# Router softmax ended in front of the first rope, ones rows filled in pieces between search steps, block 0's copy in front of block 1's normalisation

**Trace summary.** The page is one execution under the profiler, slowest core; times in us unless marked ns, Lnnn a source line. Parts: engine busy times, 40 slices in busy tenths (PEclk is TensorE's granted clock), DMA queues, the critical chain, the costliest instruction groups (busy, mean ns, idle before and its releaser), DMA issues. The chain is left out here.

```text
span 1337.6 us, 24443 instructions
## 1 busy us (share of the span) xinstructions
PE 1217.0 (91%) x7334; PEld 718.3 (54%) x7334; DVE 1020.2 (76%) x1290; ACT 759.2 (57%) x1392; POOL 524.9 (39%) x528
## 2 busy tenths in 40 slices
PE   6787499999999999999999999988899999999997
PEld 5655233333333333333333333326698899899887
DVE  6499878888888888888888888814667557656852
ACT  6445127877777777777778787872413322411320
POOL 3522276666676666400000000003443554355443
PEclk9899659999999999999999999998999999999999
DMA  9245722223122312210112011007723533453322
GB/s 267 54 166 212 227 67 60 78 77 91 57 75 79 89 56 76 68 56 25 44 45 56 25 44 45 1 1 225 225 25 108 117 74 83 119 99 55 108 33 32
DMA packets 113802, 115.04 MB, mean 86 GB/s; under 512 B 39890, under 2 KB 87773, under 8 KB 113761
## 3 DMA queue, kind: packets, MB, share of 16 engines
q1 hardware_dynamic: 90672, 92.86, 23.0%
q0 software_dynamic: 23088, 21.66, 8.7%
HBM read 67.00 MB, written 68.44 MB: 101 GB/s over the span
## 5 line engine op out<-in xcount | busy, mean ns | idle before, releaser
L1139 DVE TENSOR_REDUCE mx<-psum 128x1 f32<-128x1024 f32 x512 | 606.4, 1221 | 74.7 <-PE psum L989 74.1
L1119 ACT ACTIVATE pt<-psum 128x512 f32<-128x512 f32 x1024 | 535.9, 602 | 134.4 <-PE psum L976 131.2
L989 PE MATMUL psum<-kst,qst 48*128 48x512 f32 x1024 | 405.6, 477 | 16.1 <-DVE mx L1139 14.3
L976 PE MATMUL psum<-qst,kst 50*128 50x512 f32 x1024 | 383.9, 453 | 34.3 <-ACT pt L1119 19.8
L976 PEld LDWEIGHTS psum<-qst,kst 50*128 50x128 f32 x1024 | 170.0, 186 | 324.1 <-ACT pt L1119 296.9
L947 POOL DMA_INDIRECT slot_rows<-stage,where x256 | 251.0, 981 | 102.5 <-issue 69.1
L1004 PE MATMUL psum<-pt,vgr 128*17 128x512 f32 x2048 | 273.8, 607 | 0.7 <-ACT pt L1119 0.7
L989 PEld LDWEIGHTS psum<-kst,qst 48*128 48x128 f32 x1024 | 171.9, 191 | 49.3 <-DVE mx L1139 36.1
L1321 POOL COPY turn<-heads 128x256 f32 (+1 forms) x32 | 18.2, 576 | 368.1 <-PEq L1402 349.3
L1445 PE MATMUL psum<-w_high,h_high 128*128 128x256 f32 x512 | 145.0, 283 | 0.0
L1445 PE MATMUL psum<-w_high,h_low 128*128 128x256 f32 x512 | 144.2, 282 | 0.0
(11 more groups left out here) (139 smaller groups left out, 1243.5 us busy)
## 6 DMA issues: line engine op xcount, KB each, us to landing
w<-in_W SPq DMA_DIRECT2D x16, 1024.0 KB, 6.5
qst<-q_parts SPq DMA_DIRECT2D x192, 64.0 KB
kst<-k_parts SPq DMA_DIRECT2D x192, 64.0 KB
rows<-slot_rows SPq DMA_DIRECT2D x8, 1060.0 KB, 5.7
q_parts<-parts SPq DMA_DIRECT2D x16, 512.0 KB, 3.0
k_parts<-parts SPq DMA_DIRECT2D x16, 512.0 KB, 2.8
vgr<-values SPq DMA_DIRECT2D x16, 272.0 KB, 3.0
stage<-xrow POOLq DMA_DIRECT2D x32, 132.5 KB, 2.6
```

The costliest lines, as they stand in the source:

```text
L976: pe.matmul(ps[:, TB + BANK[("tile", u * HG + n)], :], kst[rows, par, j % HP, kt // 4, kt % 4 * P:(kt % 4 + 1) * P], qst[rows, par, half, ...
L989: last = pe.matmul(ps[:, SB + 2 * (slot_of(s) % 2) + half, :], qst[rows, par, qt // 4, j % HP, qt % 4 * P:(qt % 4 + 1) * P], kst[rows, par ...
L1119: act.activation(pt[:, u % 2, j, :], ps[:, TB + BANK[("tile", u * HG + n)], :], ACT.Exp, scale=SCALE).then_inc(exp_done, 1)
L1139: dve.tensor_reduce(mx[:, qt // 4, j, qt % 4:qt % 4 + 1], ps[:, SB + 2 * (slot_of(s) % 2):SB + 2 * (slot_of(s) % 2) + 2, :] .rearrange("p ...
```

**Old kernel.**

| what | value |
|---|---|
| median of 3 runs | 1337.84 us (1337.75 to 1339.88) |
| the profiled execution | 1339.19 us, span 1337.6 us |
| TensorE busy over the span | 1217.0 us (91%) |
| VectorE busy | 1020.2 us (76%) |
| ScalarE busy | 759.2 us (57%) |
| GpSimd busy | 524.9 us (39%) |
| first `turn` on TensorE starts | 11.24 us |
| last `value_rows` ends on TensorE | 52.35 us |
| first projection starts | 54.76 us |
| VectorE busy from 68 to 172 us | 97.32 of 104.00 us |

**Computes.**

```python
xn = layernorm(x)                                  # (4, 1024, 256)
# attention, 16 heads of 16
q, k, v = split(xn @ Wq + bq), split(xn @ Wk + bk), split(xn @ Wv + bv)
q, k = rope(q), rope(k)
inter = softmax(q @ k.T / sqrt(256)) @ v
attn = inter @ Wo + bo
# experts: each of 8 takes its 1024 best tokens of 4096
scores = softmax(xn.reshape(4096, 256) @ Wr)       # (4096, 8)
G, idx = top_k(scores.T, 1024)
h = gelu(einsum(xn[idx], W1) + b1)
ffn = zeros.at[idx].add(G * (einsum(h, W2) + b2))
return x + attn + ffn
```

**Change tried.** In program order of each engine:

- Load queue: block 1 of x is issued ahead of the identity, which has a semaphore of its own. The transposes and the cast of the identity wait for that one; `value_rows` and the first `values` wait for the weights.
- ScalarE: `turned(0)` stands in front of `roots(1)` and `normalise(1)`; both `weights` stand in front of `turned(5)`.
- TensorE: `turn(1)` stands behind `value_rows(0)`. The transposes of the probabilities stand behind the projections of both r = 0 and r = 1.
- VectorE: `probabilities()` stands in front of the first rope, no longer inside it.
- GpSimd: the load of the bit table is issued at block 2. The two fills of ones rows (32x4096 each) are gone from between the `x_low` of blocks 4 to 6 and are done in eight pieces (32x1024), one behind each of the first eight candidates of the search. Both `w_low` come right behind `x_low(5)`.

```diff
+    FILLS = 2 * HG
+    s_ident = sem("s_ident")
-    NW = 6
+    NW = 5
 # sync
             load_x(0)
-            sp.dma_start(keep.ident[:, :], a["c_ident"]).then_inc(s_w, 16)
             load_x(1)
+            sp.dma_start(keep.ident[:, :], a["c_ident"]).then_inc(s_ident, 16)
...
-            sp.wait_ge(s_ones, HP)
+            sp.wait_ge(s_ones, FILLS)
 # gpsimd
-            pool.dma_start(bits_i[:, 0:BITS, :], a["c_bits"].partition_broadcast(P)).then_inc(s_bits, 16)
...
-            def fill(hp):
-                pool.memset(stacks.kst[hp * ROWS + ROWS // 2:(hp + 1) * ROWS, :, :, :, :].bitcast(F32), 1.0).then_inc(s_ones, 1)
-            pool.wait_ge(s_w, 16 * NW)
+            pool.wait_ge(s_ident, 16)
-            pool.wait_ge(s_bits, 16)
             for n in range(NBLK):
+                if n == 2:
+                    pool.dma_start(bits_i[:, 0:BITS, :], a["c_bits"].partition_broadcast(P)).then_inc(s_bits, 16)
                 x_low(n)
-                if n >= NBLK // 2 and n < NBLK // 2 + HP:
-                    pool.wait_ge(s_xlow, n + 1)
-                    fill(n - NBLK // 2)
-                    pool.wait_ge(s_ones, n - NBLK // 2 + 1)
-                if n >= NBLK - 2:
-                    w_low(n - (NBLK - 2))
+                if n == NBLK - 3:
+                    for q in range(2):
+                        w_low(q)
...
-            with pool.Fori(0, COUNTS - 1) as n:
+            def fill(n):
+                hp, j, half = n // (2 * HG // HP), n // 2 % (HG // HP), n % 2
+                rows = slice(hp * ROWS + ROWS // 2, (hp + 1) * ROWS)
+                pool.wait_ge(s_cand, n + 2)
+                pool.memset(stacks.kst[rows, :, j, half, :].bitcast(F32), 1.0).then_inc(s_ones, 1)
+                pool.wait_ge(s_ones, n + 1)
+
+            pool.wait_ge(s_bits, 16)
+            for n in range(FILLS):
+                next_candidate(n, False)
+                fill(n)
+            with pool.Fori(FILLS, COUNTS - 1) as n:
                 next_candidate(n, False)
 # vector
             def values(n):
+                if n == 0:
+                    dve.wait_ge(s_w, 16 * NW)
...
-            dve.wait_ge(s_w, 16 * NW)
+            dve.wait_ge(s_ident, 16)
...
             soft_shift()
+            probabilities()
             dve.wait_ge(s_group, 6)
...
-                    if not before:
-                        probabilities()
 # scalar
             roots(0)
             normalise(0)
+            turned(0)
             roots(1)
             normalise(1)
-            turned(0)
...
             normalise(6)
+            for q in range(2):
+                weights(q)
             turned(5)
             normalise(7)
-            weights(0)
             turned(6)
-            weights(1)
             turned(7)
 # tensor
-            pe.wait_ge(s_w, 16 * NW)
+            pe.wait_ge(s_ident, 16)
...
             turn(0)
-            turn(1)
+            pe.wait_ge(s_w, 16 * NW)
             for n in range(NBLK):
                 value_rows(n)
+                if n == 0:
+                    turn(1)
                 if n + 2 < NBLK:
                     turn(n + 2)
...
             for r in range(2):
                 for w in (1, 0):
                     project(0, r, w)
-                if r == 0:
-                    pe.wait_ge(s_flat, 1)
-                    for half in range(2):
-                        last = pe.transpose(...)
-                    last.then_inc(s_flat_t, 1)
+            pe.wait_ge(s_flat, 1)
+            for half in range(2):
+                last = pe.transpose(...)
+            last.then_inc(s_flat_t, 1)
```

More of the change, by code:

```diff
@@ L781, in _ @@
                     project(0, r, w)
-                if r == 0:
-                    pe.wait_ge(s_flat, 1)
-                    for half in range(2):
-                        last = pe.transpose(ps[:, TRN, half * P:(half + 1) * P],
-                                            flat[:, half, :, :].rearrange("p c e -> p (c e)"), keep.ident[:, :])
-                    last.then_inc(s_flat_t, 1)
+            pe.wait_ge(s_flat, 1)
+            for half in range(2):
+                last = pe.transpose(ps[:, TRN, half * P:(half + 1) * P],
+                                    flat[:, half, :, :].rearrange("p c e -> p (c e)"), keep.ident[:, :])
+            last.then_inc(s_flat_t, 1)
             def pairs(b, last):
```

**Forecast.** The rope loop was taken as bound by VectorE from its second pass on. Its third pass 9.7 us sooner, less 0.5 us for fills, gives 9.2 us less: 1328.6 us, range 1324.8 to 1334.5.

**Outcome.** Faster: a run takes 0.67% less time than it did.

| | before | changed |
|---|---|---|
| median of 12 executions each | 1337.95 us (1335.87 to 1350.9) | 1329.53 us (1327.39 to 1344.53) |
| ratio, with its 95% interval | | 0.9933 (0.9906 to 0.996) |
| the profiled execution | 1339.19, span 1337.6 | 1344.53, span 1342.9 |

The changed kernel is faster by 0.67%, 8.4 us by the medians. Its first profiled execution was its longest: there TensorE's clock fell to half some 33 us before the end of the attention. The executions of every kernel here fall into two groups some 10 us apart, and the traces with this early fall belong to the longer one.

A forecast was written before the change was run, and what follows sets the result against it.

The forecast's parts named there:

- The main cause: Rope loop: second projections no longer wait for the softmax's end, 1.56 us inside the first rope; VectorE's last wait was 4.61 us.
- The gap before the first projection: Before the rope loop: TensorE's idle time of 2.41 us shrinks to some 0.8 us, starting the projection 1.5 us sooner.
- the clock was to stay at full: First projections: full speed instead of 0.68 granted, each pair some 2.8 us instead of about 5; half speed gives 5.8 us.
- From the first projection to the third rope pass: Rope start: projection about 52.6 us, softmax ends near 55.7, first rope near 59.7, second near 64.9, where the third pass starts.
- The first projection: Start of the rope's projections: about 52.6 us instead of 54.76, from the shorter gap and the earlier copy of block 0.
- the delay of block 1's root behind block 0's copies: Kernel start: block 0's earlier copy delays this root and the statistics of blocks 2 and 3; gain perhaps 0.6 us.
- The third pass: Rope loop: starts near 64.9 us against 74.64, 9.7 us sooner; 5.8 us at half clock speed.
- The later stages: Behind the rope loop: they should hand on whole what the third pass gains.
- The fills: Threshold search: eight fills of about 0.9 us fit beside the counting; 0.5 us taken off for those VectorE holds up.

**Why the prediction came near, and which of its steps failed.**

The forecast was 1328.6 us and faster; the kernel took 1329.53 (before 1337.95, ratio 0.9933). The total agrees, but through errors that cancel, which is luck.

The main cause is as forecast: the router softmax's end no longer stands inside VectorE's first rope, so TensorE's second pair of projections does not wait for it, and VectorE's wait of 4.61 us for that pair is gone. With that move alone the third pass of the rope loop started at 68.47 us instead of 74.64 (72.36 in another execution of the kernel before), and the attention at 150.67 instead of 155.29 (153.26), as early as with the whole change (151.3 and 151.6).

It is not the only cause. With the ones rows filled between search steps and the weights' low parts made early, and nothing else, the third pass started at 70.50 us and the attention at 151.14. With these moves and the softmax's together it started at 147.99, and the new start order adds 3.3 to 3.6 us again. Except for the kernels before and changed, each of these figures is of one trace, and before's own start of the attention varied by 2 us. In whole executions the parts are less sharp: 0.998 of before for the softmax alone (0.9941 to 1.0018), 0.9956 for the fills and low parts alone (0.9927 to 0.9984).

Step by step:

- The gap before the first projection was to shrink from 2.41 to 0.8 us, and the clock was to stay at full for that reason: the gap was 0.96 us and the granted clock 1.00 from 54 to 68 us (0.68 before). The forecast put the low clock down to the gaps; with the first gap at 2.40 us again, the granted clock was 0.76 in another execution of the kernel before and 0.88 with the softmax alone moved. From the first projection to the third rope pass 12.3 us were forecast and 12.2 came, against 19.9 before.
- The first projection was to come at 52.6 us. This step failed: it came at 57.19 and 56.90. The forecast counted the delay of block 1's root behind block 0's copies, not that GpSimd's subtraction for block 0 would now fall on VectorE's shift of block 1. That 0.16 us operation took 2.09 us, and the statistics of the next blocks, which stand behind it, started at 15.82 us instead of 13.04; TensorE idled 3.2 us, ran its next value rows at a lower clock (0.72 granted from 23 to 29 us) and waited 1.20 us instead of 0.22 for VectorE's copy of the logits. Holding the subtraction until the shift was done brought the shift to 0.16 us and the first projection to 52.11. The Trainium skill, page GPSIMD Engine Reference, section Key points, says that GpSimd shares its SBUF interfaces with VectorE, with contention where VectorE runs in a 2-port mode or has two SBUF inputs. The shift has two (0.16 us alone, 2.09 beside the subtraction), and the trace agrees; the statistics, with one input, kept their 1.40 us beside the same subtraction when it was held until the shift was done.
- The third pass was to start 9.7 us sooner: it started 5.25 us sooner, and the late first projection (4.6 us behind its forecast) accounts for the difference.
- The later stages were to hand that gain on whole. This failed twice, in opposite directions. The search for the thresholds ran behind the rope, and ScalarE's splits stand behind its counts, so that VectorE waited 1.49 and 0.48 us for the last two splits, and 5.25 us were 3.38 at the rope's end. The fills are not to blame: with the softmax moved alone, and the fills in their old place, the same 2.0 us of waits came. Then the attention's first part took 69.9 to 70.1 us instead of 73.0, since the clock rose at about 190 us instead of 202: 3 us that the forecast did not have.
- The fills were to cost 0.5 us. No wait for them shows in the traces; each took some 0.94 us while the search waited for ScalarE anyway.

In sum, the first trace of before against the second of the changed kernel gives 4.0 us at the attention's start, 3.0 from the clock at its start, 0.3 lost in its middle, 2.7 in its last group (33.5 against 30.8 us; the clock fell at about 898 us before), 0.2 in the output stage: 9.6 us in the profiled spans (1337.6 to 1328.0). Against the second trace of before (span 1334.2) it is 2.0, 2.7, 0.3 lost, 0.0 and 1.8: 6.2 us. So some 2 to 4 us are the change's own work in the norm stage, about 3 are the clock at the attention's start, and the rest depends on the execution.

Open: why the clock rises sooner when the softmax was early. It did so in all five such traces (at 184 to 190 us against 196 to 202). Counted from the attention's first memset, the rise came after 38.2 to 38.7 us in these five and after 42.7 to 47.1 in the three others, although TensorE's last idle time before it ended 31.1 us after the memset in all eight. In one of the five the clock fell back and the gain was lost, two of the three others are from another chip, and no run changed the clock alone. So these 3 us are not shown to be the change's.

Open too is whether any of these kernels makes the early fall in the last group likelier. By the mean granted clock it came in 3 of 24 executions of the changed kernel, but in 20 of 36 of the three other kernels with the softmax early, and in 27 of 64 of before (17 of 35, 7 of 19 and 3 of 10). Of the 12 executions of before that ran beside the first of the changed kernel, 3 took over 1343 us. The 8.4 us between the medians do not rest on it: without these three and the one long execution of the changed kernel it is 8.3.

**What to carry to other kernels.**

Work that nobody needs yet should not stand between two engines' first hand-over: taken out of the first rope, 1.6 us of softmax freed a wait of 4.6 us. When an operation is moved forward, look at what its followers on other engines now run beside: a GpSimd operation over two SBUF tiles can stretch a tiny VectorE operation to its own length, and here it cost more ahead of the next blocks' statistics (2.8 us later) than behind them. And where times differ by less than a per cent, compare landmarks of several traces: the attention's start in the kernel before differed by 2.0 us between two of them.

**What the runs showed of the hardware.**

- A VectorE operation of 0.16 us over SBUF tiles took 1.9 to 2.1 us beside a GpSimd subtraction of 2.35 us, and 0.16 with the subtraction held. The other way round, GpSimd's operations of 0.19 us on the candidates were stretched, mostly to 0.8 or 1.2 us and at most to 2.5, beside VectorE's additions and subtractions between SBUF tiles.
- The last attention group, with TensorE working in short bursts, kept the full clock in some executions and fell to half in others of the same kernel: 30.8 against 43.1 us. Whole executions differ by some 10 us for it.
- The time at which the clock rises differs between executions of one kernel: 202 and 196 us in the kernel before. The Trainium skill, page TensorE: Matmul & The Clock Gate, section What's actually happening, says that the number of matmuls at the low clock at a kernel's start varies from run to run of one kernel. The traces show the same of a rise in the middle of a kernel, with the 202 and 196 us just told.
